# A two-layer vision tower on one core: inverse deviations by exp and ln, routing steps moved, and the gate of the last ten expert pairs multiplied on VectorE

### Which function is being tuned?

```python
def _layernorm(x, axis=-1, eps=1e-05):
    m = jnp.mean(x, axis=axis, keepdims=True)
    v = jnp.var(x, axis=axis, keepdims=True)
    return (x - m) / jnp.sqrt(v + eps)
...
def _L1_ffn_ref(x, Wr, br, Wup, bup, Wgate, bgate, Wdown, bdown):
    router_scores = jax.nn.softmax(xt @ Wr + br, axis=-1)
    fs = _grouped_routing_scores(router_scores)     # sort each expert's scores, sum groups of 64,
                                                    # keep the best groups, divide by the token's sum
    up = jnp.einsum('td,edh->teh', xt, Wup) + bup
    gate = jnp.einsum('td,edh->teh', xt, Wgate) + bgate
    h = jax.nn.silu(up) * gate * fs[:, :, None]
    out = jnp.einsum('teh,ehd->td', h, Wdown) + fs @ bdown
...
    h = _layernorm(h + _L0_attn_ref(...)); h = _layernorm(h + _L0_ffn_ref(...))
    h = _layernorm(h + _L1_attn_ref(...)); h = _layernorm(h + _L1_ffn_ref(...))
```

### Which lines change?

It has three parts. (1) The roots on ACT and the reciprocals on DVE become two operations on ACT, `exp(-0.5 * ln(v + eps))`, with one table set for both; several table preloads go. (2) The PE steps of the routing from `groups` on are put at earlier half steps (56, 66, 71, 78 become 54, 60, 63, 68). (3) For pairs 22 to 31 ACT no longer takes `gate` out of PSUM and POOL no longer multiplies: DVE adds the bias and multiplies by `uu` in one operation from PSUM; DVE's order of weighing becomes 0, 1, 22, 2, 3, 23, ... 18, 19, 31, 20, 21, the loads of the scores follow in the order 0, 22, 2, 4, 24, 6, ..., and the high and low splits of pairs 0 to 3 come after pair 31.

```diff
-TURN = {"scores": 5, "shift": 45, "sums": 52, "groups": 56, "selected": 66, "counts": 71, "total": 78}
+TURN = {"scores": 5, "shift": 45, "sums": 52, "groups": 54, "selected": 60, "counts": 63, "total": 68}
+LATE = 22
+EARLY = LATE - 2
+ORDER = [q for i in range(XP - LATE) for q in (2 * i, 2 * i + 1, LATE + i)] + list(range(EARLY, LATE))
+FB_LOADS = [q for i in range(EARLY // 4) for q in (4 * i, LATE + 2 * i, 4 * i + 2)] + [EARLY]
...
+        def weighed(p):
+            return ORDER.index(p) + 1
+        def copied(u):
+            return u + 1 if u < 2 * LATE else 2 * LATE + (u - 2 * LATE) // 2 + 1
@@ sync
-            for f in range(XP // FP):
+            for f, p in enumerate(FB_LOADS):
                 if f >= FB:
-                    sp.wait_ge(s_hw_ready, FP * (f - FB + 1))
+                    sp.wait_ge(s_hw_ready, weighed(FB_LOADS[f - FB] + FP - 1))
@@ tensor, up stage
-                if u >= 2:
-                    pe.wait_ge(s_ug_ready, u - 1)
+                if u >= 2 * LATE + 2 and u % 2:
+                    pe.wait_ge(s_hh_ready, u // 2)
+                elif u >= 2:
+                    pe.wait_ge(s_ug_ready, copied(u - 2))
@@ scalar
             def deviation(n, half):
                 act.wait_ge(s_var_psum, 2 * n + half + 1)
-                act.activation(sd[:, 0, hs_(half)], ps[:, 3 * half, 0:HALF], ACT.Sqrt, bias=C("eps"))\
-                   .then_inc(s_sdn_ready, 1)
+                act.activation(sd[:, 0, hs_(half)], ps[:, 3 * half, 0:HALF], ACT.Ln, bias=C("eps")).then_inc(s_ln_ready, 1)
+                act.wait_ge(s_ln_ready, 2 * n + half + 1)
+                act.activation(rs[:, 0, hs_(half)], sd[:, 0, hs_(half)], ACT.Exp, scale=-0.5).then_inc(s_sdn_ready, 1)
...
+                if u % 2 and p >= LATE:
+                    continue
@@ gpsimd
-                if u % 2:
+                if u % 2 and u < 2 * LATE:
@@ vector
             def rescale(n, half, dst):
                 v.wait_ge(s_sdn_ready, 2 * n + half + 1)
-                chain(v.reciprocal(rs[:, 0, hs_(half)], sd[:, 0, hs_(half)]))
...
-            for p in range(XP):
+            def gate_hidden(p):
+                v.wait_ge(s_ug_ready, copied(2 * p))
+                v.wait_ge(s_ug_psum, 2 * p + 2)
+                v.wait_ge(s_hh_ready, p)
+                v.scalar_tensor_tensor(hh[:, p].rearrange("p (h n) -> p h n", h=2), ps[:, 6:8, 0:HALF], bgate[:, p:p + 1],
+                                       uu[:, p % 2].rearrange("p (h n) -> p h n", h=2), ALU.add, ALU.mult)\
+                 .then_inc(s_hh_ready, 1)
+
+            def weigh_hidden(p):
+                f = [p in range(q, q + FP) for q in FB_LOADS].index(True)
                 v.wait_ge(s_hh_ready, p + 1)
-                v.wait_ge(s_fb_ld[p // FP % FB], 32 * (p // FP // FB + 1))
-                v.tensor_tensor(hh[:, p], hh[:, p], fb[:, p // FP % FB, p % FP], ALU.mult).then_inc(s_hw_ready, 1)
-                if p >= XP - HEAD:
-                    split_hidden(p - XP + HEAD)
+                v.wait_ge(s_fb_ld[f % FB], 32 * (f // FB + 1))
+                v.tensor_tensor(hh[:, p], hh[:, p], fb[:, f % FB, p % FP], ALU.mult).then_inc(s_hw_ready, 1)
+
+            for p in ORDER:
+                if p >= LATE:
+                    gate_hidden(p)
+                if p == EARLY:
+                    for q in range(HEAD):
+                        split_hidden(q)
+                weigh_hidden(p)
```

More of the change, by code:

```diff
@@ L49 @@
 AHEAD = 3
-TURN = {"scores": 5, "shift": 45, "sums": 52, "groups": 56, "selected": 66, "counts": 71, "total": 78}
+TURN = {"scores": 5, "shift": 45, "sums": 52, "groups": 54, "selected": 60, "counts": 63, "total": 68}
[3 more added lines that the diff above has]
+FB_LOADS = [q for i in range(EARLY // 4) for q in (4 * i, LATE + 2 * i, 4 * i + 2)] + [EARLY]
 TINY = 1e-37
+LOG_EXP = "natural_log_exp_and_others"
 FB = 3
@@ L329, in build @@
         s_sdn_ready = sem("s_sdn_ready")
+        s_ln_ready = sem("s_ln_ready")
         s_x_ready = sem("s_x_ready")
@@ L429, in _ @@
             fs_rows = fs_dram.rearrange("(p j) n -> j p n", j=2)
-            for f in range(XP // FP):
+            for f, p in enumerate(FB_LOADS):
                 if f >= FB:
-                    sp.wait_ge(s_hw_ready, FP * (f - FB + 1))
+                    sp.wait_ge(s_hw_ready, weighed(FB_LOADS[f - FB] + FP - 1))
                 for j in range(2):
-                    sp.dma_start(fb[XH * j:XH * j + XH, f % FB],
-                                 fs_rows[j:j + 1, FP * f:FP * f + FP, :].to_broadcast([XH, FP, NT]))\
+                    sp.dma_start(fb[XH * j:XH * j + XH, f % FB], fs_rows[j:j + 1, p:p + FP, :].to_broadcast([XH, FP, NT]))\
                       .then_inc(s_fb_ld[f % FB], 16)
@@ L854, in _ @@
         def _(act):
-            act.preload_act_table(ACT.Sqrt)
+            act.preload_act_table_set(LOG_EXP)
             act.memzero(qt[:, :, NT:NT + QP]).then_inc(s_act_n, 1)
@@ L911, in head_deviation @@
                         act.wait_ge(psum, half + 1)
-                        act.activation(hsd[:, x_], ps[:, bank, HALF:HALF + QT // 2], ACT.Sqrt, bias=C("eps"))\
+                        act.activation(hsd[:, x_], ps[:, bank, HALF:HALF + QT // 2], ACT.Ln, bias=C("eps"))\
                            .then_inc(s_hsd_ready, 1)
+                        act.wait_ge(s_hsd_ready, x_ + 1)
+                        act.activation(hrs[:, x_], hsd[:, x_], ACT.Exp, scale=-0.5).then_inc(s_hrs_ready, 1)
                     def scale_queries(half):
@@ L937, in attention @@
                     head_deviation(3, s_qvar, 1, 4)
-                    act.preload_act_table(ACT.Exp)
                     keep_values_t(1, 2)
@@ L1074, in split_hidden @@
             def split_hidden(p):
-                act.wait_ge(s_hw_ready, p + 1)
+                act.wait_ge(s_hw_ready, weighed(p))
                 if p >= HS:
@@ L1101, in _ @@
                     split_weights(WU + p + 1)
-            act.preload_act_table(ACT.Sqrt)
+            act.preload_act_table_set(LOG_EXP)
             act.wait_ge(s_ag_ready, TTN)
-            act.activation(sdf[:], ag[:, :, 1], ACT.Sqrt, bias=C("eps", TT)).then_inc(s_sdn_ready, 1)
+            act.activation(sdf[:], ag[:, :, 1], ACT.Ln, bias=C("eps", TT)).then_inc(s_ln_ready, 1)
+            act.wait_ge(s_ln_ready, 7)
+            act.activation(rsf[:], sdf[:], ACT.Exp, scale=-0.5).then_inc(s_rsf_ready, 1)
             act.wait_ge(s_rsf_ready, 2)
@@ L1234, in attention @@
                     ins.then_inc(s_scal_ready, 1)
-                    def invert(x_):
-                        v.wait_ge(s_hsd_ready, x_ + 1)
-                        v.reciprocal(hrs[:, x_], hsd[:, x_]).then_inc(s_hrs_ready, 1)
                     def keep_raw(dst, half, bank, squares):
@@ L1259, in attention @@
                     keep_raw(kc, 0, 0, s_sq_k)
-                    invert(0)
                     over_deviation(0, kc, 0, 6, s_khat_ready)
                     keep_raw(kc, 1, 2, s_sq_k)
-                    invert(1)
                     spread_keys(0, 0)
@@ L1266, in attention @@
                     keep_raw(cx, 0, 4, s_sq_q)
-                    invert(2)
                     spread_keys(0, 1).then_inc(s_kb_ready, 1)
@@ L1272, in attention @@
                     keep_raw(cx, 1, 6, s_sq_q)
-                    invert(3)
                     over_deviation(3, cx, 1, 4, s_qhat_ready)
@@ L1572, in _ @@
                     v.bn_aggr(ag[:, i - 1], bn[:, i - 1]).then_inc(s_ag_ready, 1)
-            v.wait_ge(s_sdn_ready, 7)
-            v.reciprocal(rsf[:], sdf[:]).then_inc(s_rsf_ready, 1)
             v.wait_ge(s_rsf_ready, 1)
```

### Where does the old version spend its time?

One profiled execution on the slowest core, in us unless ns is written; L12 is line 12 of the kernel. 1 busy time (PEld: TensorE's weight loads), 2 busy tenths in 40 slices (PEclk: granted clock), 3 DMA queues, 4 the chain that ended last, 5 costly groups with the idle time before them and its releaser, 6 DMA issues.

```text
span 392.9 us, 6587 instructions
## 1 busy us (share of the span) xinstructions
PE 333.2 (85%) x2521; PEld 285.0 (73%) x2521; DVE 250.0 (64%) x454; ACT 194.6 (50%) x368; POOL 163.8 (42%) x179
## 2 busy tenths in 40 slices
PE   4989799879786798798769999899997837999992
PEld 3856588746543476687459999799997737999981
DVE  0045799562444688775478999637199997555425
ACT  1124655455235365465566666465665532666621
POOL 0001143100000017431258898688999992444410
PEclk9999999999888699699999999999999985999998
DMA  7998600020000000000000000000588881000002
GB/s 257 461 429 387 289 2 3 2 107 2 0 0 0 0 2 0 3 2 3 1 0 3 0 2 2 0 3 2 128 199 216 194 217 27 3 1 2 2 0 60
DMA packets 8606, 29.50 MB, mean 75 GB/s; under 512 B 1600, under 2 KB 2816, under 8 KB 8192
## 3 DMA queue, kind: packets, MB, share of 16 engines
q1 hardware_dynamic: 8576, 29.09, 22.5%
HBM read 28.35 MB, written 0.74 MB: 74 GB/s over the span
## 4 chain that ended last, share of the span: by engine, by line
PE 64%; DVE 23%; ACT 5%; issue 4%; DMA 3%; SPq 0%; POOL 0%; DVEq 0%
PE ps L810 14%; PE ps L830 14%; DVE into L1557 9%; PE ps L478 6%; PE ps L643 5%; PE ps L718 4%; PE ps L490 3%; PE ps L627 2%; PE ps L651 2%; ACT tmp L976 2%; PE ps L612 2%; PE ps L508 2%; PE ps L727 2%; DVE tmp L1222 1%; PE ps L545 1%
## 5 line engine op out<-in xcount | busy, mean ns | idle before, releaser
L810 PE MATMUL ps<-parts 128*128 128x288 f32 x768 | 106.2, 297 | 8.3 <-issue 5.4
L810 PEld LDWEIGHTS ps<-parts 128*128 128x128 f32 x768 | 102.6, 188 | 11.1 <-issue 11.0
L1153 POOL TENSOR_TENSOR parts<-into,parts 128x256 fp32r<-128x256 f32 x64 | 56.2, 896 | 17.9 <-ACT parts L886 17.8
L830 PE MATMUL ps<-h_parts,parts 128*128 128x288 f32 x384 | 54.6, 305 | 8.1 <-DVE h_parts L1551 8.1
L830 PEld LDWEIGHTS ps<-h_parts,parts 128*128 128x128 f32 x384 | 53.7, 197 | 9.4 <-issue 9.4
L1176 POOL TENSOR_TENSOR into<-qt,hb 128x576 f32<-128x576 f32 x32 | 50.6, 1581 | 8.3 <-ACT hb L1095 8.2
L1557 DVE TENSOR_TENSOR into<-into,tmp 128x576 f32<-128x576 f32 x32 | 44.1, 1442 | 8.1 <-DMA tmp<-fs_dram 8.0
L1127 POOL TENSOR_TENSOR xr<-ha,cst 128x216 f32<-128x216 f32 x16 | 10.0, 644 | 92.2 <-ACT ha L902 73.1
L1551 DVE TENSOR_TENSOR h_parts<-into,h_parts 128x576 fp32r<-128x576 f32 x32 | 25.8, 806 | 22.6 <-ACT h_parts L1079 22.6
L1153 POOL TENSOR_TENSOR parts<-wdown,parts 128x256 fp32r<-128x256 f32 x32 | 25.4, 796 | 29.6 <-ACT parts L886 29.6
L1095 ACT ACTIVATE hb<-ps,bgate 128x576 f32<-128x576 f32 x32 | 23.8, 744 | 25.2 <-PE ps L810 25.2
(11 more groups left out here) (222 smaller groups left out, 529.4 us busy)
## 6 DMA issues: line engine op xcount, KB each, us to landing
tmp<-fs_dram SPq DMA_DIRECT2D x32, 288.0 KB, 4.5
wdown<-wdown_in SPq DMA_DIRECT2D x1, 4096.0 KB, 35.5
big<-patches_in SPq DMA_DIRECT2D x3, 576.0 KB, 8.4
into<-wa_in SPq DMA_DIRECT2D x2, 512.0 KB, 8.1
into<-wa_in SPq DMA_DIRECT2D x1, 1024.0 KB, 4.7
big<-w_proj_in SPq DMA_DIRECT2D x3, 256.0 KB, 6.4
cst<-cst_in SPq DMA_DIRECT2D x1, 577.5 KB, 8.2
out<-big SPq DMA_DIRECT2D x6, 96.0 KB, 1.9
```

The source lines that it names most:

```text
L810: ins = pe.matmul(ps[:, 4 + 2 * (u % 2) + half, 0:HALF], w_parts[:, u % WS, w_part, k * P:(k + 1) * P], x_part[:, k, hs_(half)], start=(k ...
L830: ins = pe.matmul(ps[:, 2 * half + c, 0:HALF], w_parts[:, (WU + p) % WS, w_part, c * P:(c + 1) * P], h_parts[:, p % HS, h_part, hs_(half)] ...
L1153: pool.tensor_tensor(w_parts[:, u % WS, 1], w_, w_parts[:, u % WS, 0].bitcast(F32), ALU.subtract)\
```

### How fast was the old version?

| what | us |
|---|---|
| median of 3 runs (lowest, highest) | 397.1 (395.71, 398.6) |
| the profiled execution, its own time | 394.71 |
| its span | 392.9 |
| busy: PE, DVE, ACT, POOL | 333.2, 250.0, 194.6, 163.8 |
| granted clock of TensorE, mean | 0.949 |
| POOL, multiply up by gate, one of 32 (L1176) | 1.58 |
| DVE, an operation with a scalar and a PSUM operand, 128x576 (L1518) | 0.82 |
| PE idle before the down stage (before L830) | 8.1 |
| DMA issue to landing, one of 32 broadcasts of 288 KB | 4.5 (median) |

### Did it help?

The kernel now needs 1.8% more time.

The changed kernel takes 403.6 us (median, 402.3 to 405.9) against 396.4 us (394.7 to 398.6): the ratio is 1.0185, with a 95% interval of 1.0111 to 1.0259. It is slower by 7 us, where 8 us less were forecast. The profiled execution took 405.9 us, with a span of 403.6 us. It is the slowest of its four and that of before the fastest (394.7 us), so the two spans lie 10.7 us apart where the medians lie 7 us apart.

The account below looks back on a forecast made before the run. The down stage on PE was taken to set the end, starting late because DVE is still weighing. Norms 4, earlier down stage 2 and clock 2 us came off 397.1 us: 389 us, 380 to 396 us in 8 cases of 10.

Parts of the forecast that it names:

- the norms: Three reciprocals of 1.96 us on the chain become an exp on ACT put at 0.5 us: 4 us less together.
- an earlier down stage: End of weighing: ten rounds from pair 22's gate near 283 us let the down stage start only 2 us sooner.
- a steadier clock: PE gets many small pauses instead of one of 8 us; of some 3 us lost to slow clock, 2 return.
- ten rounds and a split end near 325 us: Late pairs, from pair 22's gate near 283 us: three weighings and a gate take 4.5 us, ending 2 us sooner.
- strongest way to no gain: Late pairs' score loads, issued only after the previous two are weighed, may stall DVE 10 us in all, giving 399 us.
- the chance of a slower kernel: Whole kernel: slower by over 1%, given 0.06, against 0.76 for faster and 0.18 for within 1%.
- The weighing: DVE's multiplying by scores, 1.44 us an operation before, falls to about 1.2 us with POOL freer.
- VectorE's own work would hold TensorE through the PSUM banks: Late pairs: three weighings and a gate take DVE 4.5 us against PE's 3.3 us a pair, so PE is held.
- The routing steps: DVE idles 3.6 and 3.7 us for late-placed matmuls; last step ten half steps earlier, scores land about 8 us sooner.

### Why was the prediction wrong?

The forecast was 389 us: 4 us from the norms, 2 us from an earlier down stage and 2 us from a steadier clock, off 397.1 us. The changed kernel took 403.6 us against 396.4.

**The main cause is the loads of the router's scores.** The late pairs are the ten, 22 to 31, whose gate VectorE multiplies; a round is one such gate and three weighings by the scores. The scores come in three buffers of two pairs each, and a buffer that holds two late pairs is used in two rounds, so it comes free only when the second is weighed. Its reload waits for that on the one queue, and the loads of early pairs stand behind it. VectorE waited 28.7 us for scores against 8.0 before, two rounds took 11.7 us where TensorE needs 6.3, and the down stage began at 337.6 us instead of 326.7. With six buffers of one pair, loaded in the order of weighing, the same change took 389.4 us against 397.2 (ratio 0.9801 against 1.0185), and those waits fell to 10.0 us. The size of the buffers is the larger part: six buffers of one pair, loaded in the order of the change, took 394.0 us against 398.4 (0.9896). The rest, for the order in the queue, is hardly clear of the spread, and no run tried a second queue. Not all of the 10.9 us is the loads' either: the first late gate began at 285.3 us, against 283.9 us with loads in order of use, and the clock from 240 to 265 us was 0.86 against 1.00; this was before any wait for a reload.

**The step that failed** is "ten rounds and a split end near 325 us". It reckoned a round from busy time alone, three weighings of 1.2 us and a gate of 0.8 us, 4.5 us, and took the scores to be there. A round took 5.8 us, of which VectorE worked only about 3.3, and the rounds ended near 337 us. The loads stood in the forecast only as its strongest way to no gain: late pairs' loads that stall VectorE for 2 us in every second round, 10 us in all, 399 us. For the late pairs that was right (four waits, 10.8 us in all). What it left out are the early pairs' loads behind them: four more waits, 9.9 us in all. Together 20.7 us came, twice what was named, and the chance of a slower kernel was put at 0.06. The trace of before gave no ground for so low a chance. It showed the DMA 0.88 busy from 292 to 300 us, while the scores came at 1.44 us a pair and with no wait of VectorE after the first, so little room was left to make up for a pause.

**The weighing** was put at 1.2 us and took 0.82 us (mean) with less work on GpSimd; before it took 1.44 us. So the claim that VectorE's own work would hold TensorE through the PSUM banks was much too strong. With only the first three loads of scores made (one run, 384.3 us), a round took 3.4 us, which is VectorE's work, against TensorE's 3.2 us, and TensorE waited 0.2 us for the gates. In the kernel as changed TensorE did wait 9.4 us for them, but because they stood behind weighings that waited for scores.

**The norms** were put at 4 us. Done alone they gained 4.8 us (392.4 against 397.2): an exp of 0.44 us on ScalarE in place of a reciprocal of 1.96 us on VectorE. The reciprocal stood three times on the chain; the exp stands on it twice.

**The routing steps** were to bring the scores 8 us sooner. They began to be used at 277.1 us instead of 284.0, about 7 us sooner, norms included; norms and steps without the third part brought it from 283.2 us (norms alone) to 278.1, 5.1 us. One of the two waits that the 8 us rested on, of 3.7 us, is put down by the profile to no engine, so it was not shown to be TensorE's. The earlier scores were worth nothing by themselves: norms and steps together took 393.1 us, against 392.4 for the norms alone. Earlier weighing made GpSimd slow earlier. Its work for a pair rose from 2.85 to 4.32 us, more than TensorE's 3.2 us, and GpSimd was then on the chain from 277 to 330 us. The forecast counted no time for it as such, but its 2 us rested on it.

**The clock** was to give back 2 us, as many small pauses would replace a long one. It went the other way. The granted clock was 0.80 from 290 to 315 us, where it had been 1.00, and 0.79 from 315 to 340 us (0.80 before); such values are means of stretches at the full and at the half clock. TensorE was busy for 16.3 and 16.4 of these 25 us; before, for 20.5 and 16.1. One piece of 48 matmuls on the chain took 9.25 us, where 48 take 6.3 us at the full clock. With the loads in order of use the clock was 1.00 and 0.86 in the same stretches.

**The third part without its loads' fault may be a gain.** With loads in order of use the whole change took 389.4 us, against 393.1 with the first two parts only; the ratios are 0.9801 and 0.9881, and their intervals overlap, so the gain is not shown clear of the spread. That the forecast's 389 us is the time of this repaired kernel does not make its sum right; that is luck. It gave the fault no term and put VectorE's load and its effect too high.

### What carries over to other kernels?

When an order of use changes, follow the buffers that are refilled in it: a buffer that holds two things used far apart is freed by the later one, and one queue that waits for it holds back every load behind it. Before pricing the engines of such a loop, look at the DMA share. Here it was 0.88 before the change, and the pauses that the new order put into the queue were not made good. Moving work off a busy engine pays only if what that work waits for comes in the new order too. Smaller buffers come free sooner but need more issues, and these take time of the queue as well.

### What did the runs show of the hardware that was not expected?

- VectorE and GpSimd slow each other when both read SBUF. A multiply of 128x576 with both inputs in SBUF took 1.29 us on VectorE beside a busy GpSimd and 0.75 us beside an idle one; on GpSimd it took 1.91 us beside a weighing VectorE and 1.43 us before. VectorE's operation with one input in PSUM stayed at 0.81 us.
- Loads of 144 KB moved the same scores as loads of 288 KB without loss of rate: 226 GB/s over 20 us, against 205 GB/s in a burst of the larger ones, and landed in 3.3 us (median) instead of 5.6. An issue took the queue 0.6 us at either size, so the smaller ones took twice the queue's time.
- The granted clock fell to 0.50 (1.2 of 2.4 GHz) in the stretch from 300.6 to 303.9 us of the changed kernel, after 8.6 us in which TensorE had been busy for 4.4.
